# Routed experts in a perceiver block: slot arithmetic, first down products, order of the end, and the copy of expert results

## The edit

The slots of the last tile get a buffer of their own (`slot_last`), and so are written without a wait for the earlier tile's row writes; that wait moves to GpSimd's own row scatter. The slot is formed in eight dependent waves in place of eleven: the updates of the running counts follow the slot, and for the last tile are left out, and the two tables of block numbers become one table with a column more. The first down product comes in step 0, ahead of the wait for the row table. The copy of results out of PSUM goes from VectorE to ScalarE, there behind the gate activation and the copy of the next turned tokens. Two of the first four token loads are issued behind the load of the row table. The order of the tail, of the loads at the end and of the final sums is new.

```diff
--- before.py
+++ after.py
@@ -81,19 +81,20 @@
          ("s", 0), ("x", 9.5), ("a", 3), ("s", 1), ("x", 10), ("c", 2), ("x", 11), ("b", 4), ("s", 2), ("a", 4),
          ("x", 12.5), ("b", 5), ("s", 3), ("a", 4.5), ("b", 6), ("a", 4.6), ("x", 12), ("x", 14), ("b", 6.5),
          ("x", 13), ("x", 15), ("a", 4.7), ("b", 7), ("a", 5), ("x", 16), ("b", 7.5), ("b", 9), ("x", 17), ("a", 6)]
-TAIL_ORDER = [("y", 18, 7), ("b", 1, 6), ("a", 0, 7), ("u", 0), ("a", 0.5, 7), ("c", 1, 5), ("b", 2, 6), ("a", 1, 7),
-              ("a", 2, 7), ("g", 0), ("f", 0), ("h", 0), ("b", 3, 6), ("g", 1), ("a", 3, 7), ("a", 4.5, 7),
-              ("a", 4.6, 7), ("a", 4, 7), ("b", 4, 6), ("u", 1), ("b", 5, 6), ("b", 6, 6), ("a", 4.7, 7),
-              ("b", 6.5, 6), ("u", 2), ("f", 1), ("a", 5, 7), ("b", 7, 6), ("g", 2), ("f", 2), ("b", 7.5, 6),
-              ("h", 1), ("c", 2, 5), ("h", 2), ("a", 6, 7), ("d", 0), ("b", 1, 7), ("b", 9, 6), ("b", 2, 7),
-              ("b", 3, 7), ("u", 3), ("g", 3), ("r", 0), ("c", 1, 6), ("b", 4, 7), ("g", 4), ("b", 5, 7), ("f", 3),
-              ("d", 1), ("h", 3), ("b", 6, 7), ("b", 6.5, 7), ("g", 5), ("b", 7, 7), ("c", 2, 6), ("d", 2), ("u", 4),
-              ("f", 4), ("f", 5), ("r", 1), ("b", 7.5, 7), ("r", 2), ("u", 5), ("b", 9, 7), ("d", 3), ("h", 4),
-              ("h", 5), ("d", 4), ("r", 3), ("w", 0), ("r", 4), ("d", 5), ("ids", 0), ("eid", 0), ("r", 5), ("w", 1)]
+TAIL_ORDER = [("y", 18, 7), ("b", 1, 6), ("a", 0, 7), ("u", 0), ("c", 1, 5), ("a", 0.5, 7), ("b", 2, 6), ("a", 1, 7),
+              ("a", 2, 7), ("g", 0), ("g", 1), ("f", 0), ("f", 1), ("a", 3, 7), ("h", 0), ("a", 4, 7), ("b", 3, 6),
+              ("b", 4, 6), ("g", 2), ("b", 5, 6), ("a", 4.7, 7), ("u", 1), ("a", 4.5, 7), ("a", 4.6, 7), ("a", 5, 7),
+              ("b", 6, 6), ("b", 6.5, 6), ("b", 7, 6), ("b", 7.5, 6), ("c", 2, 5), ("f", 2), ("h", 1), ("a", 6, 7),
+              ("u", 2), ("b", 1, 7), ("d", 0), ("b", 9, 6), ("h", 2), ("b", 2, 7), ("g", 3), ("u", 3), ("b", 3, 7),
+              ("b", 4, 7), ("d", 1), ("f", 3), ("b", 5, 7), ("r", 0), ("r", 1), ("g", 4), ("f", 4), ("h", 3),
+              ("b", 6, 7), ("u", 4), ("c", 1, 6), ("b", 6.5, 7), ("b", 7, 7), ("u", 5), ("b", 7.5, 7), ("d", 2),
+              ("b", 9, 7), ("g", 5), ("r", 2), ("d", 3), ("f", 5), ("w", 0), ("h", 4), ("h", 5), ("d", 4), ("r", 3),
+              ("ids", 0), ("r", 4), ("eid", 0), ("d", 5), ("r", 5), ("c", 2, 6), ("w", 1)]
 E_PRE = 6
 
 PE_TILES = (6, 7, 5)
-RES_ORDER = (0, 6, 1, 7, 2, 3, 5, 4)
+LOAD_ORDER = (0, 1, 6, 2, 7, 3, 5, 4)
+RES_ORDER = (0, 1, 2, 6, 3, 7, 4, 5)
 PICKS = 12
 WAVES = 12
 
@@ -221,6 +222,7 @@
         row_u = sb("row_u", [P, NBLK * CAP // P], U32)
         gate_j = sb("gate_j", [P, TOPK, NT])
         slot_now = sb("slot_now", [P, TOPK], U32)
+        slot_last = sb("slot_last", [P, TOPK], U32)
 
 
         taken = sb("taken", [P, 3 * E + 2])
@@ -228,8 +230,8 @@
         blocks_all = taken[:, 3 * E:3 * E + 1]
         eid_col = taken[:, 3 * E + 1:3 * E + 2]
         wk = sb("wk", [P, 8, E])
-        ids_all, old_all = (big[:, 3 * GW + 2 * WQ + NT * E * n:3 * GW + 2 * WQ + NT * E * (n + 1)].rearrange(
-            "p (t e) -> p t e", t=NT) for n in range(2))
+
+        ids_all = big[:, 3 * GW + 2 * WQ:3 * GW + 2 * WQ + NT * (E + 1)].rearrange("p (t e) -> p t e", t=NT)
         chosen_now = sb("chosen_now", [P, E], BF16)
         block_1 = sb("block_1", [P, 1])
         eid_i = sb("eid_i", [1, P], I32)
@@ -348,6 +350,10 @@
 
         def is_last(t):
             return isinstance(t, int) and t == NT - 1
+
+        def slots_of(t):
+
+            return slot_last if is_last(t) else slot_now
 
         def normed(t):
 
@@ -474,10 +480,12 @@
             load_own(4)
             load_own(5)
             sp.wait_ge(scattered, 16 * TOPK * NT)
-            for g in range(QBUF):
-                load_tokens(sp, g)
+            load_tokens(sp, 0)
+            load_tokens(sp, 1)
             sp.wait_ge(row_set, 16 * TOPK * NT)
             sp.dma_start(row_of[:, :], row_units).then_inc(ld_r, 16)
+            load_tokens(sp, 2)
+            load_tokens(sp, 3)
             sp.wait_ge(eid_ready, 1)
             for g in range(NQ):
                 if g + WBUF < NQ:
@@ -486,7 +494,7 @@
             for k in range(QBUF):
                 sp.wait_ge(st_y[k], 16 * QB * (NQ // QBUF))
             done(sp, "q_xT_pe", NQ - 1)
-            for t in RES_ORDER:
+            for t in LOAD_ORDER:
                 sp.dma_start(res_blk[t], y_rows[P * TOPK * t:P * TOPK * (t + 1), :].rearrange("(p j) d -> p (j d)", j=TOPK)).then_inc(
                     ld_res(t)[0], 16)
             for t in RES_ORDER:
@@ -612,22 +620,24 @@
 
             def r_scatter(t):
                 pool.wait_ge(zero_done, 16 * ZEROS + 16)
-                pool.wait_ge(S["r_slot"], WAVES * t + WAVES)
+                pool.wait_ge(S["r_slot"], WAVES * t + 9)
 
                 n = int(is_last(t))
                 g.tensor_tensor(held_p[:, n:n + 1], half_neg[:, :], half_neg[:, :], ALU.mult)
                 for j in range(TOPK):
                     g.indirect_dma_start(
-                        out=xs, out_offset=bass.IndirectOffsetOnAxis(ap=slot_now[:, j:j + 1], axis=0),
+                        out=xs, out_offset=bass.IndirectOffsetOnAxis(ap=slots_of(t)[:, j:j + 1], axis=0),
                         in_=normed(t), in_offset=None).then_inc(scattered, 16)
 
             def r_rows(t):
+                if is_last(t):
+                    pool.wait_ge(row_set, 16 * TOPK * t)
                 g.tensor_scalar(row_now[:, :], row_now[:, :], float(P * TOPK), None, ALU.add).then_inc(zeroed, 1)
                 pool.wait_ge(zeroed, t + 13)
                 g.tensor_tensor(held_p[:, 2:3], half_neg[:, :], half_neg[:, :], ALU.mult)
                 for j in range(TOPK):
                     g.indirect_dma_start(
-                        out=row_table, out_offset=bass.IndirectOffsetOnAxis(ap=slot_now[:, j:j + 1], axis=0),
+                        out=row_table, out_offset=bass.IndirectOffsetOnAxis(ap=slots_of(t)[:, j:j + 1], axis=0),
                         in_=row_now[:, j:j + 1], in_offset=None).then_inc(row_set, 16)
 
             run_tiles(pool, {
@@ -858,8 +868,9 @@
                 dve.wait_ge(ld_r, 32)
                 dve.wait_ge(su_ev, SETUP)
                 logits_t = bank(7)[:, D:D + E]
+                v.tensor_tensor(biased[:, :], logits_t, rb_sb[:, :], ALU.add).then_inc(S["r_pick"], 1)
                 v.tensor_copy(logit[:, t, :], logits_t).then_inc(S["r_pick"], 1)
-                step(6, v.tensor_tensor(biased[:, :], logits_t, rb_sb[:, :], ALU.add))
+                dve.wait_ge(S["r_pick"], PICKS * t + 5)
                 v.memset(held[:, :], 0.0)
                 step(7, v.max(top_v[:, :], biased[:, :]))
                 v.memset(held[:, :], 0.0)
@@ -883,7 +894,8 @@
                 def wave(n, *ins):
                     ins[-1].then_inc(S["r_slot"], 1)
                     dve.wait_ge(S["r_slot"], WAVES * t + n)
-                cnt, rank, more, new, ids, diff, over, slot = (wk[:, n, :] for n in range(8))
+                cnt, rank, more, new, over, slot, own, diff = (wk[:, n, :] for n in range(8))
+                old, ids = ids_all[:, t, 0:E], ids_all[:, t, 1:E + 1]
                 local, add = (bank(6)[:, E * n:E * n + E] for n in range(2))
                 if part == 0:
                     done(dve, "r_rank_pe", t)
@@ -894,32 +906,36 @@
 
                     wave(2, v.tensor_tensor(more, cnt, room_of, ALU.is_gt),
                          v.scalar_tensor_tensor(new, cnt, float(-CAP), room_of, ALU.add, ALU.is_gt),
-                         v.tensor_copy(tokens_of, cnt),
                          v.tensor_tensor(over, rank, room_of, ALU.is_ge),
                          v.tensor_tensor(slot, rank, last_of, ALU.add))
                     wave(3, v.tensor_tensor(new, new, more, ALU.add),
-                         v.tensor_tensor(slot, slot, room_of, ALU.subtract))
-                    wave(4, v.scalar_tensor_tensor(room_of, new, float(CAP), room_of, ALU.mult, ALU.add))
+                         v.tensor_tensor(slot, slot, room_of, ALU.subtract),
+                         v.tensor_tensor(own, last_of, over, ALU.mult))
                     return
 
+
                 v.memset(held[:, :], 0.0)
-                wave(5, v.tensor_tensor_scan(ids, ones_f[:, 0:E], new, blocks_all, ALU.mult, ALU.add))
-                wave(6, v.tensor_copy(blocks_all, ids[:, E - 1:E]),
-                     v.tensor_copy(ids_all[:, t, :], ids),
-                     v.tensor_tensor(old_all[:, t, :], ids, new, ALU.subtract),
-                     v.scalar_tensor_tensor(diff, ids, float(CAP), last_of, ALU.mult, ALU.subtract))
-                wave(7, v.scalar_tensor_tensor(new, new, float(-CAP), diff, ALU.mult, ALU.add),
-                     v.tensor_tensor(more, more, diff, ALU.mult))
-                wave(8, v.tensor_tensor(over, new, over, ALU.mult),
```

(53 more changed lines are left out.)

## The program it belongs to

```python
# x: 16 x 64 tokens of 256; two attention layers come first, then the routed feed-forward:
x = x + cross_attention(layernorm(x), ctx, seg)
x = x + attention(layernorm(x))
x = x + ffn(layernorm(x))

def ffn(x):                      # n = 1024 tokens, D = 256, E = 64 experts, F = 64, K = 4
    flat = x.reshape(b * t, d)
    logits = flat @ router_w
    scores = softmax(logits)
    _, topk_idx = top_k(logits + router_bias, K)
    topk_scores = take_along_axis(scores, topk_idx)
    topk_scores = topk_scores / topk_scores.sum(-1)
    comb = zeros((n, E)).at[arange(n), topk_idx].set(topk_scores)
    g = silu(einsum('nd,edf->nef', flat, wg))
    u = einsum('nd,edf->nef', flat, wu)
    routed = einsum('ne,nef,efd->nd', comb, g * u, wd)
    shared = sum over s of (silu(flat @ swg[s]) * (flat @ swu[s])) @ swd[s]
    return routed + shared
```

## Where the time went without the edit

| what | value |
|---|---|
| time, median of 3 runs | 451.2 us (448.23 to 451.95) |
| the profiled execution, its own time | 449.9 us |
| its span | 448.1 us |
| TensorE matmul busy | 404.4 us, 90% |
| VectorE busy | 286.0 us, 64% |
| ScalarE busy | 152.7 us, 34% |
| GpSimd busy | 186.1 us, 42% |
| mean granted TensorE clock | 0.98 of full speed |

### Profiler output for the unedited kernel

How to read it: one execution, slowest core, us unless ns; L and a number is a source line. 1 busy time by engine, 2 the same in 40 slices (tenths; PEclk the granted TensorE clock), 3 DMA queues, 4 the chain that set the end, 5 groups by cost and what they waited for, 6 DMA issues and landing times.

```text
span 448.1 us, 11228 instructions
## 1 busy us (share of the span) xinstructions
PE 404.4 (90%) x4287; PEld 344.2 (77%) x4287; DVE 286.0 (64%) x804; ACT 152.7 (34%) x291; POOL 186.1 (42%) x245
## 2 busy tenths in 40 slices
PE   4999999999999999999999999999658999997933
PEld 3867788879879789799798798888557888885722
DVE  1266455679778778778688697486774755545117
ACT  2124335344353453453453452533022223221100
POOL 4921020030470460550641632807531777777700
PEclk9999999999999999999999999999969999999969
DMA  8942990000100100103600175618184999991065
GB/s 257 345 111 110 393 393 27 23 4 23 49 3 26 47 0 23 47 0 119 232 0 0 47 205 162 243 10 320 47 236 141 358 378 380 376 368 30 2 253 215
DMA packets 45394, 67.27 MB, mean 150 GB/s; under 512 B 7993, under 2 KB 39881, under 8 KB 44336
## 3 DMA queue, kind: packets, MB, share of 16 engines
q1 hardware_dynamic: 32512, 51.59, 33.6%
q0 software_dynamic: 5632, 8.43, 5.4%
q10 hardware_dynamic: 7216, 6.79, 4.9%
HBM read 48.63 MB, written 22.07 MB: 158 GB/s over the span
## 4 chain that ended last, share of the span: by engine, by line
PE 51%; POOL 18%; issue 15%; DMA 7%; DVE 4%; ACT 2%; ACTq 1%; POOLq 1%; SPq 0%; DVEq 0%
PE ps L1204 10%; POOL token_results L648 8%; PE ps L1348 6%; PE ps L1326 6%; PE ps L1365 5%; POOL row_of_slot L629 3%; PE ps L1300 3%; PE ps L1290 3%; POOL expert_tokens L620 3%; PE ps L1427 3%; PE ps L1381 2%; PE ps L1533 2%; DMA row_of_slot<-row_now,slot_now 2%; PE ps L1405 2%; DMA seg_i<-in_seg_dram 2%
## 5 line engine op out<-in xcount | busy, mean ns | idle before, releaser
L587 POOL TENSOR_TENSOR rstd<-rstd,half_neg 128x1 f32<-128x1 f32 x8 | 4.5, 558 | 123.9 <-DVE rstd L695 123.9
L648 POOL DMA_INDIRECT token_results<-is_all,row_u x32 | 31.5, 983 | 25.1 <-DVE is_all L995 15.9
L629 POOL DMA_INDIRECT row_of_slot<-row_now,slot_now x32 | 32.6, 1020 | 8.6 <-issue 8.3
L1472 PE MATMUL ps<-xT,big 128*128 128x256 f32 x128 | 30.9, 394 | 1.7 <-DVE OT L995 1.7
L1096 ACT ACTIVATE pool_b<-pool_b 128x1024 f32<-128x1024 f32 x16 | 16.9, 1057 | 43.5 <-DVE pool_b L764 43.5
L1326 PE MATMUL ps<-early,queries 64*64 64x128 f32 x1024 | 31.6, 272 | 0.0
L620 POOL DMA_INDIRECT expert_tokens<-rn,slot_now x28 | 28.3, 1009 | 7.6 <-issue 7.6
L761 DVE TENSOR_REDUCE x_max<-ps 128x8 f32<-128x1024 f32 x16 | 19.5, 1218 | 18.5 <-PE ps L1326 18.5
L1326 PEld LDWEIGHTS ps<-early,queries 64*64 64x64 f32 x1024 | 27.8, 133 | 3.6 <-issue 3.6
L1348 PEld LDWEIGHTS ps<-kv_nat,xpT 128*128 128x128 f32 x256 | 29.2, 192 | 1.5 <-issue 1.5
L1348 PE MATMUL ps<-kv_nat,xpT 128*128 128x65 f32 x256 | 30.1, 276 | 0.1
(11 more groups left out here) (271 smaller groups left out, 986.1 us busy)
## 6 DMA issues: line engine op xcount, KB each, us to landing
expert_tokens<-big SPq DMA_DIRECT2D x8, 1024.0 KB, 11.0
big<-in_experts_dram SPq DMA_DIRECT2D x2, 1536.0 KB
xpT<-expert_tokens ACTq DMA_DIRECT2D x6, 512.0 KB
big<-in_experts_dram SPq DMA_DIRECT2D x16, 192.0 KB
early<-in_ctx_dram SPq DMA_DIRECT2D x8, 256.0 KB, 2.9
big<-in_w_o_dram SPq DMA_DIRECT2D x1, 2048.0 KB
early<-in_experts_dram SPq DMA_DIRECT2D x1, 1536.0 KB
queries<-in_experts_dram SPq DMA_DIRECT2D x1, 1536.0 KB
```

Source lines behind the costliest of these rows:

```text
L629: g.indirect_dma_start(out=row_table, out_offset=bass.IndirectOffsetOnAxis(ap=slot_now[:, j:j + 1], axis=0), in_=row_now[:, j:j + 1], in_o ...
L648: g.indirect_dma_start(out=y_rows, out_offset=bass.IndirectOffsetOnAxis(ap=row_u[:, u:u + 1], axis=0), in_=y_blk[k][:, j * D:(j + 1) * D], ...
L1472: last = m.matmul(bank(2 * part + k)[:, 2 * P * n:2 * P * n + 2 * P], w[:, k, c, P * n:P * n + P], xT[:, c, 2 * v:2 * v + 2, :], start=(c ...
```

## Expected

GpSimd was taken to bound the kernel from the first expert step on; about 6.2 us at the second group's first scatter plus 2 us at the end made 8.2, from 451.2 to 443.0 us, range 439.0 to 447.5.

## On the chip

Faster: a run takes 0.87% less time than it did.

| | before | changed |
|---|---|---|
| median of 8 runs | 449.67 us | 445.66 us |
| ratio, 95% interval | | 0.9913 (0.9892 to 0.9933) |
| span of the profiled execution | 448.1 us | 443.3 us |
| VectorE busy | 286.0 us, 64% | 265.8 us, 60% |
| ScalarE busy | 152.7 us, 34% | 169.0 us, 38% |

The account below looks back on a forecast made before the run.

Parts of the forecast that it names:

- What paces the kernel: From the first expert step to the end: GpSimd bounds the kernel, 59 result scatters after the fifth at 1.285 us each.
- what the slots give: Last tile's slots: the 1.57 us wait for row writes goes; shorter arithmetic and a later sum save about 1.3 us more.
- the sum for the start of group 1's scatters: Start of the second group's scatters: 4.0 + 1.0 + 1.2, about 6.2 us earlier.
- perhaps 2 us on the row table's path: Row table's load, behind four token loads: with two of them later its path gains perhaps another 2 us.
- the copy's engine to be no danger: ScalarE's added copy: steps stretching from 4.7 to 5.9 us would give about 455 us; slower by over 1% had chance 0.04.
- The next step can start 4.0 us before: TensorE's step after its first: starts 4.0 us before 338.9, because the 1.92 us wait for the row table closes.
- the forecast's own 3 us for the tokens: TensorE's first step: becomes the limit, about 3 us earlier but longer by one down product of 1.1 us.
- That step no longer holds a down product, 1.0 us: TensorE's step after its first: 1.0 us saved because the first down product has left it.
- About 1 us sooner: ScalarE's copy of group 1's results: starts about 1 us sooner against GpSimd; 1.2 in the sum.
- The end: After the last scatter: VectorE's 3.11 us wait for tile 6's product eased by the new order, counted as 2 us.

## Looking back

### Why the prediction was right in direction and too large in size

The forecast was 443.0 us, 8.2 us less; measured were 445.66 us against 449.67, 4.0 us less (0.87%), within the range given (439.0 to 447.5) but under the 1% for which 0.84 was laid; what came had a chance of 0.12. In part the time came so near by luck: the forecast counted from 451.2 us, the median of three runs, and eight runs of the kernel before gave 449.67. From there its 8.2 us would have led to 441.5. What paces the kernel and what the slots give were foreseen; the sum for the start of group 1's scatters was not.

A step, in what follows, is TensorE's work on eight expert blocks, and group g is the results of step g, which GpSimd scatters in four indirect DMAs.

**What caused the gain.** The last tile's slots, the places to which GpSimd scatters its tokens, got a buffer of their own, with shorter arithmetic ahead of them. Before, VectorE wrote them at 316.77 us, after a wait of 1.57 us for row writes that still read the same buffer; now at 313.57. All that follows hangs on it: the last scatters of tokens, the row table (to which token each result belongs), the experts' steps, and GpSimd's 59 scatters without a gap. With the slot part alone put into the kernel before, the ratio was 0.9931, and 0.9942 in a second set, against 0.9913 for the whole change, and group 1's first scatter stood at 346.61 us against 346.43. With only the buffer shared again the changed kernel fell back to 0.9974: the wait for the row writes returned, 1.94 us, and hid most of what the arithmetic had gained (slots at 315.93 us). The two halves need each other: without the buffer the arithmetic is not seen, and with the old arithmetic, by the rows of the kernel before, the buffer would bring 1.57 us (not tried). With the end's 1.2 to 1.5 us added, the slot part accounts for the 4.0 us, and what is left for the rest of the change is not clear of noise.

**What the prediction had right.** It said that GpSimd paces the rest from group 1's first scatter on (before, even from its first one): from there to the last scatter it took 75.8 us before and 76.1 after, with only "issue" between scatters in both. It put the slots' lead at 1.57 + 1.3 us = 2.9; the lead was 3.2. It also expected perhaps 2 us on the row table's path from two token loads moved behind the table's load: from the last row write's issue to that load it took 5.2 and 6.1 us with the loads ahead, and 3.9 to 4.3 in the five kernels with two of them behind. That is 1 to 2 us, but the changed kernel could not use them: TensorE did not wait for the table any more. It took the copy's engine to be no danger: with ScalarE's copies TensorE kept its step of 4.68 us (340.42 to 345.10), and with the copies back on VectorE a step took 4.67 us (340.74 to 345.41) and group 1's first scatter came 0.2 us later after the turn of the table; the ratio was then 0.9930 (0.9907 to 0.9952), not clear of 0.9913.

**The step that failed** is the sum for group 1's first scatter, 6.2 us, by way of the early down product. It was 3.89 us, and each of the sum's three terms was too large:

- "The next step can start 4.0 us before": it started 2.68 us before. TensorE had step 0's tokens 2.69 us earlier, the wait of 1.92 us for the row table closed, and the down product took 1.1 us, as forecast; these three make 3.5, and by the forecast's own 3 us for the tokens 3.8, not 4.0. What it left out is that the product also has to wait for VectorE's copy of the turned hidden values, 0.78 us, which in a later step hides under the gate and up products of the next step. The stretch ahead of it, part of it at the lower clock, took 0.1 us more.
- "That step no longer holds a down product, 1.0 us": it became 0.41 us shorter, 4.27 in place of 4.68. The forecast took the step for a sum of TensorE's own work. Without the product TensorE turned the hidden values 0.9 us sooner in the step, and then stood 0.44 us until ScalarE had copied the next turned tokens (339.31 to 340.32), which the next products need; before, that copy had run under the down product.
- "About 1 us sooner" by ScalarE's copy, 1.2 in the sum: from the next step's start to group 1's scatter it took 6.01 us and before 6.81, 0.80 us less. Before, group 0's scatters held GpSimd; now it waits for the copy, and its first scatter starts 0.78 us after the copy's end (345.65 to 346.43).

With the down product put back into step 1, the time did not change (0.9914 from four executions, against 0.9913), and group 1's first scatter followed 12.36 us behind step 0's turn of hidden values in place of 12.96. So the early down product feeds GpSimd a group that it then idles behind for 3.67 us. In step 0 it took the place of the wait of 1.92 us for the row table that the change had otherwise removed.

**The end** was put at 2 us and gave 1.2 in the two traces (22.0 to 20.8 us), 1.5 in the mean of all that bear on it: the wait of 3.11 us for tile 6's sum went, but 0.69, 0.59 and 0.51 us came, for a load and for two sums of TensorE. With the old order put back into the changed kernel, the stretch was 21.8 us, and the ratio 0.9962.

### What to carry to other kernels

When one engine works off a long queue without a gap, look for the first item from which on it never waits; only what moves that item moves the end, and an earlier start ahead of it turns into idle time. A write that waits for readers of its own buffer is worth a second buffer first: as long as it waits, no shortening of the arithmetic in front of it is seen. Before moving work into a wait, check what that work itself waits for, and what hid that wait where it stood before. And before counting the work as gone from where it stood, look for what ran under it there.

### What the runs showed of the hardware

TensorE's clock after a pause varied between executions and cost up to a microsecond here. TensorE's granted clock was 1.00 when it went idle ahead of step 0, for 2.95 us in the changed kernel and for 3.71 us in the kernel with the old end order, which is the same up to there:

```profile
325.66 1.95 PE L1224 MATMUL ps<-ident,extra 128*128 128x128 f32 x8 [2.95 <-DMA extra<-expert_tokens]
```

```profile
325.77 1.95 PE L1224 MATMUL ps<-ident,extra 128*128 128x128 f32 x8 [3.71 <-DMA extra<-expert_tokens]
```

The windows are of busy time and granted clock (stretch, its length, busy us of PE, PEld, DVE, ACT and POOL, then PEclk, DMA share, GB/s), first of the changed kernel:

```profile
325.70:330.70 5.00, 3.81 (x26) 3.44 (x28) 4.76 (x8) 2.29 (x2) 0.00 (x0) 0.50 0.36 120
330.70:335.70 5.00, 4.11 (x58) 3.50 (x58) 1.92 (x3) 1.40 (x2) 0.00 (x0) 0.89 0.83 249
...
332.50:335.00 2.50, 1.60 (x16) 1.18 (x18) 1.38 (x2) 1.14 (x2) 0.00 (x0) 1.00 0.82 277
```

and of the kernel with the old end order:

```profile
325.70:330.70 5.00, 3.73 (x26) 3.40 (x28) 4.68 (x7) 2.29 (x2) 0.00 (x0) 0.50 0.31 87
330.70:335.70 5.00, 4.43 (x30) 3.86 (x27) 1.22 (x2) 1.40 (x2) 0.00 (x0) 0.59 0.74 250
...
332.50:335.00 2.50, 2.50 (x14) 2.37 (x12) 0.69 (x1) 0.83 (x2) 0.00 (x0) 0.55 0.70 227
```

In both the first 5 us ran at 0.50, the lower of the two levels, 1.2 GHz. The second 5 us ran at 0.89 in one and 0.59 in the other, a mean over a part at 1.2 and a part at 2.4 GHz, and from step 0's first turned tokens to the turn of the row table it took 10.29 us (325.66 to 335.95) against 11.18 (325.77 to 336.95). The fall moves too: with the first down product in step 1, TensorE idled 3.15 us at the same place and turned the first tokens still at 1.00 (1.20 us for the eight in place of 1.95); there the clock fell to 0.50 only at about 329.0 us, 1.7 us behind the start of the first turned tokens, and the stretch was 0.9 us shorter. The Trainium skill, "TensorE: Matmul & The Clock Gate", section "Part 1: The HAM clock gate", describes a half and a full state of the clock and says that the point of its rise varies from run to run; the rows agree, with 0.50 and 1.00 in the short windows and a rise between 331 and 332 us in one execution and between 334 and 335 in the other.

Scatters took 1.290 us each in the changed kernel and its variants (with the copies on VectorE 1.291), and 1.285 in the kernel before (with the slot part alone 1.286). Neither the copies' engine nor the early down product by itself is the cause, for 1.29 stays with either put back; whether the order of the tail or the later token loads is, was not tried. Over 59 scatters it makes 0.3 us.
